# Constant rows and columns of the attention buffers: set by VectorE and by GpSimd inside the opening steps

**Trace summary.** How to read it: one execution, slowest core, us unless ns; L and a number is a source line. 1 busy time by engine, 2 the same in 40 slices (tenths; PEclk the granted TensorE clock), 3 DMA queues, 4 the chain that set the end, 5 groups by cost and what they waited for, 6 DMA issues and landing times. The chain is left out here.

```text
span 1049.9 us, 20937 instructions
## 1 busy us (share of the span) xinstructions
PE 960.6 (91%) x7428; PEld 652.0 (62%) x7428; DVE 613.3 (58%) x1890; ACT 506.7 (48%) x934; POOL 578.4 (55%) x875
## 2 busy tenths in 40 slices
PE   3489999999999999999999838999899999999993
PEld 1366777777777777777776526666556566565562
DVE  4277878787878777777877656898512222122121
ACT  0357676767676676767675437676111211111110
POOL 1545666565656565656564452565704554655645
PEclk9699999999999999999999877999999999999997
DMA  6164443535353535443544002221124354665422
GB/s 200 55 170 126 123 131 107 146 103 135 95 151 101 138 104 137 118 130 97 134 113 129 28 19 84 64 79 42 44 92 105 84 122 109 115 144 117 107 64 22
DMA packets 100830, 109.76 MB, mean 105 GB/s; under 512 B 32488, under 2 KB 87680, under 8 KB 100730
## 3 DMA queue, kind: packets, MB, share of 16 engines
q1 hardware_dynamic: 68576, 99.79, 34.0%
q0 software_dynamic: 30720, 7.92, 5.5%
q10 hardware_dynamic: 1434, 0.75, 0.3%
HBM read 70.60 MB, written 44.71 MB: 110 GB/s over the span
## 5 line engine op out<-in xcount | busy, mean ns | idle before, releaser
L688 DVE TENSOR_REDUCE score_max<-max_ring 100x1 f32<-100x361 f32 x512 | 265.7, 526 | 114.4 <-PE max_ring L1015 114.1
L538 POOL TENSOR_TENSOR q_stacked<-minus_max_T,quarter_rows_bf 32x800 bf16<-32x800 bf16 x64 | 97.1, 1518 | 182.5 <-ACT minus_max_T L879 182.5
L841 ACT ACTIVATE probs<-scores 121x800 f32<-121x800 f32 x189 | 158.0, 836 | 37.1 <-PE scores L1036 35.1
L1015 PE MATMUL max_ring<-k_stacked,q_stacked 96*100 96x361 bf16 x512 | 166.0, 329 | 2.6 <-DVE score_max L688 1.9
L1700 POOL DMA_INDIRECT out<-y,output_row x64 | 126.7, 1980 | 26.4 <-issue 26.4
L1784 ACT ACTIVATE expert_silu<-gate_psum 128x500 f32<-128x500 f32 (+1 forms) x48 | 28.1, 586 | 209.9 <-PE up_psum L1737 209.9
L1814 DVE TENSOR_TENSOR hidden<-expert_silu,up_psum 128x500 f32<-128x500 f32 (+1 forms) x48 | 32.3, 674 | 154.8 <-ACT expert_silu L1784 154.8
L1064 PE MATMUL sum_bank<-probs,v 120*32 120x100 f32 (+1 forms) x3072 | 106.4, 256 | 5.5 <-ACT probs L841 5.2
L1036 PE MATMUL scores<-q_stacked,k_stacked 128*121 128x200 bf16 x756 | 101.4, 257 | 0.0
L1064 PEld LDWEIGHTS sum_bank<-probs,v 120*32 120x32 f32 (+1 forms) x3072 | 63.6, 109 | 58.5 <-ACT probs L841 36.5
L1002 PE MATMUL ring<-wv,ctx_over_std_T 128*120 128x256 f32 (+1 forms) x384 | 97.7, 378 | 0.0
(11 more groups left out here) (205 smaller groups left out, 1704.2 us busy)
## 6 DMA issues: line engine op xcount, KB each, us to landing
k_stacked<-k_rows SPq DMA_DIRECT2D x96, 180.5 KB, 3.4
k_rows<-k_hi_and_lo SPq DMA_DIRECT2D x32, 361.0 KB, 3.0
ctx_raw<-in_ctx SPq DMA_DIRECT2D x32, 360.0 KB
q_stacked<-q_of_pairs_rows SPq DMA_DIRECT2D x96, 100.0 KB, 2.7
expert_rows_weighted<-zeros SPq DMA_DIRECT2D x16, 503.9 KB
rows<-expert_rows_weighted SPq DMA_DIRECT2D x16, 503.9 KB
q_of_pairs_rows<-q_of_pairs SPq DMA_DIRECT2D x32, 200.0 KB, 1.9
expert_gate<-in_w_gate SPq DMA_DIRECT2D x16, 352.0 KB, 5.9
```

Of the source, the lines that this page charges most:

```text
L538: nc.gpsimd.tensor_tensor(qt[b % 4][MAX, slots(k), :, :], mT[MAX, :].unsqueeze(1).to_broadcast([32, HH, LQ]) .rearrange("p (g i) q -> p g ...
L688: nc.vector.reduce_max(mx[b % 2][:, h:h + 1], mring[h % 2][0:LQ, 0:LK], axis=X).then_inc(max_emptied[h % 2], 1)
L841: nc.scalar.activation(probs[u % 2][0:KN[u % KT], :, :].rearrange("p (c h) q -> p c (h q)", c=2), score_banks(b, u)[0:KN[u % KT], :, 0:4 * ...
L1015: nc.tensor.matmul(mring[i][0:LQ, 0:LK], qt[b % 4][ALL, 2 * g + k, i, :], kt[b % 4][ALL, 2 * g + k, :], start=True, stop=True).then_inc(ma ...
```

**Starting point.**

- time, median of 3 runs: 1054.74 us (1051.41 to 1056.43)
- time of the profiled execution: 1051.6 us
- its span on the core: 1049.9 us
- TensorE busy: 960.6 us (91%)
- VectorE busy: 613.3 us (58%)
- GpSimd busy: 578.4 us (55%)
- ScalarE busy: 506.7 us (48%)

**Task.**

```python
def _L0_xattn_ref(Q, K, V, Wq, Wk, Wv, Wo, g_pre, b_pre, g_ln, b_ln):   # K = V = ctx, Q = layernorm(x)
    Qn = layernorm(Q, g_pre, b_pre)
    Kn = layernorm(K, g_pre, b_pre)
    q = (Qn @ Wq.T).reshape(B, LQ, H, DH_Q)
    k = (Kn @ Wk.T).reshape(B, LK, H, DH_Q)
    v = (V @ Wv.T).reshape(B, LK, H, DH_V)
    L = jnp.einsum('bqhd,bkhd->bhqk', q, k) / TEMP
    L = jnp.clip(L, -10000.0, 10000.0)
    A = jax.nn.softmax(L, axis=-1)
    O = jnp.einsum('bhqk,bkhd->bqhd', A, v).reshape(B, LQ, DIM_O)
    O = layernorm(O, g_ln, b_ln)
    O = O + jax.nn.gelu(O @ Wo.T, approximate=False)
    return O
x = x + jnp.tanh(g_xattn[0]) * _L0_xattn_ref(_layernorm(x), ctx_1024, ctx_1024, ...)
x = x + jnp.tanh(g_ffn[0]) * _L0_ffn_ref(_layernorm(x), ...)   # 16 experts, two for each token
```

**Modification.** VectorE fills the ones rows of key buffer t+4 at the end of each of the opening steps t = -4 to -1. GpSimd fills the ones columns of the values after its own first steps: buffer 0 after step -4, 1 after step -3, 2 and 3 after step -2. SyncE waits for a key buffer's ones just before it loads the keys of the first batch in that buffer; TensorE waits for a value buffer's ones just before the first weighted sum that reads it.

```diff
--- before.py
+++ after.py
@@ -471,12 +471,13 @@
                 def stack_k(b):
                     s, w = b % 2, b % 4
                     sp.wait_ge(k_kept[s], 16 * (b // 2 + 1))
+                    if b < 4:
+                        sp.wait_ge(kt_ones, b + 1)
                     src = k_rows[s].rearrange("(g p) (l c) -> l p g c", g=4, l=2)
                     for c in range(3):
                         sp.dma_start(kt[w][32 * c:32 * c + 32, :, :].rearrange("p (g k) t -> p g (k t)", k=KH),
                                      src[c % 2]).then_inc(kt_loaded[w], 16)
 
-                sp.wait_ge(kt_ones, 4)
                 for t in range(-3, B):
                     if has(t + 5):
 
@@ -599,15 +600,12 @@
                     if has(t - 1):
                         add_to_x(t - 1)
 
-                for s in range(4):
-                    nc.gpsimd.memset(kt[s][MAX, :, :], 1.0).then_inc(kt_ones, 1)
-                pool.wait_ge(kt_ones, 4)
-                for s in range(4):
-                    for t in range(KT):
-                        last = nc.gpsimd.memset(v[s][:, t, :, DH:2 * DH], 1.0)
-                last.then_inc(ones_set, 1)
                 for t in range(-4, B + 1):
                     step(t)
+                    for s in {-4: [0], -3: [1], -2: [2, 3]}.get(t, []):
+                        for k in range(KT):
+                            last = nc.gpsimd.memset(v[s][:, k, :, DH:2 * DH], 1.0)
+                        last.then_inc(ones_set, 1)
 
             @block.vector
             def _(dve):
@@ -808,6 +806,8 @@
                 def program(clips):
                     for t in range(-4, B + 1):
                         step(t, clips)
+                        if t < 0:
+                            nc.vector.memset(kt[t + 4][MAX, :, :], 1.0).then_inc(kt_ones, 1)
 
                 either(dve, program)
 
@@ -1056,6 +1056,8 @@
                     if u == 0:
                         wait_emptied(pe, "V0", b)
                         wait_emptied(pe, "V12", b)
+                        if b < 4:
+                            pe.wait_ge(ones_set, b + 1)
                         if b:
                             pe.wait_ge(sums_taken, b)
                     for part in range(2):
@@ -1193,8 +1195,6 @@
                         weighted(t, 5)
                     if x:
                         scores_for_max(t + 1, 15, clips)
-
-                pe.wait_ge(ones_set, 1)
 
                 def program(clips):
                     for t in range(-3, B + 1):
```

**Outcome.** About level: a run takes 0.4% less time than it did.

| | before | changed |
|---|---|---|
| median | 1052.43 us (13 runs, 1049.67 to 1056.43) | 1048.25 us (13 runs, 1045.29 to 1050.98) |
| ratio, 95% interval | | 0.996 (0.9945 to 0.9975) |
| span of the profiled execution | 1049.9 us | 1048.9 us |

The change makes the kernel 0.4% faster, 4.2 us by the medians. The profiled execution of the changed kernel, 1050.98 us, is the slowest of its 13. The predicted time of 1047.4 us lies close to the measured one, but partly because the median of before that it started from, 1054.74 us, was high: the predicted gain was 7.3 us. A gain of over 0.5%, which I held likeliest, it just misses.

A forecast was written before the change was run, and what follows sets the result against it. Before the steady part, a chain of first operations was taken to set the time, waiting for GpSimd's fills. Starting it earlier, -9.6 us, plus 2.3 for the fourth fill gave -7.3: 1047.4 us from 1054.74, range 1043.5 to 1051.5.

The forecast's parts named there:

- A gain of over 0.5%: Whole kernel: faster with chance 0.72, against 0.24 for within 0.5% and 0.04 for slower.
- The start of the chain: Opening, batch 0: GpSimd, freed of both fills, takes the statistics about when they end, 9.6 us earlier.
- strongest way to no gain: Opening: VectorE's fills and GpSimd's operations hold one another up, or fills take twice the estimate; time about 1055 us.
- Three of the four fills are free: VectorE, opening: first fill runs during batch 0's work, second and third fit idle times of 2.83 and 3.24 us.
- The fourth fill costs 2.3 us: Behind batch 0's maxima: the fill delays VectorE by about 2.3 us, which TensorE probably loses for good.
- Nothing else is lost in the opening: Opening: nothing else seems to hold the chain; the sum has only -9.6 and +2.3 us.
- The later stages follow the start: Stages after the opening only follow the start, so they should move along with the -7.3 us.

**Why the gain was smaller than predicted.**

The kernel became 0.4% faster because the chain of first operations starts 9.5 us earlier. The largest single part of the missing gain is that the last of VectorE's four fills gives 4.5 us of this back, where 2.3 us were forecast. The prediction had the right direction and the right mechanism; that term of its sum was too small, and further losses it did not have at all.

The intervals below run between the starts of ScalarE's normalisations of x, one for each batch; the two traces of the changed kernel are of two executions.

1. **The start of the chain: right.** The prediction said that GpSimd would take batch 0's statistics 9.6 us earlier with the fills out of its way. From the end of the statistics to the first normalisation the kernel before needs 11.81 us and the changed one 2.29 us: 9.52 us. With all fills on GpSimd, behind the chain, so that VectorE is idle beside it, it is 2.28 us. So the first fill on VectorE and GpSimd's operations beside it do not hold one another up, which was half of the prediction's strongest way to no gain. The other half was fills of twice the estimate, three of which would end beyond their gaps and give back 2.5 us each. A fill holds VectorE for 3.12 us, 1.2 times the estimate; and by the prediction's own rows twice the estimate, 5.2 us, overruns the two gaps of 2.83 and 3.24 us that it named by 2.4 and 2.0 us.
2. **Three of the four fills are free: right in one comparison, not in every execution.** With the fourth alone moved to GpSimd, the interval from the statistics of batch 0 to the normalisation of batch 5 was 64.77 us; with all four moved, 64.88 us. But in the changed kernel's first trace the second and the third fill ended beyond VectorE's idle times: TensorE waited 0.92 and 1.25 us for VectorE behind them (0.30 and 0.35 us in the second trace), and its clock fell behind both. So the way to no gain that the prediction named came true in part there: the interval between batches 1 and 2 is 10.52 us in this trace and 9.21 us in the other.
3. **The fourth fill costs 2.3 us: mis-sized.** This fill stands at the end of step -1, behind batch 0's last maxima. It costs 4.5 us in the opening: the interval between the normalisations of batches 3 and 4 is 19.20 us with it and 14.68 us with it alone moved to GpSimd. By the medians the move saved 2.0 us (1046.78 to 1044.78 us). This is the main cause of the smaller gain. It has two parts. First, the fill holds VectorE for 3.12 us, not 2.6: its row has 2.46 us, and 0.66 us of idle time stand ahead of it. TensorE waits 2.99 us for it. The Trainium skill, "VectorE: DVE Perf Modes", section "Zero memsets can be issued as uint32 (trn2)", says that a memset takes one cycle per element whatever the dtype; this trace agrees that two-byte elements save nothing: 3.12 us for 2888 two-byte elements is 1.08 ns each, and the fill of 1024 four-byte elements in the setup, with the 0.16 us of idle time ahead of its 0.91 us, comes to 1.04 ns. Second, behind that wait TensorE's granted clock falls to 0.50 of its full 2.4 GHz, and eight matmuls of 1.03 us take 1.87 us. With TensorE kept busy in the same wait by matmuls that nothing reads, the clock stayed at 1.00 and the interval fell from 19.20 to 17.60 us: 1.6 us of the 4.5 are the half clock, and the other 2.9 us the wait. The prediction had summed engine times and left the clock out.
4. **Nothing else is lost in the opening: wrong.** Between batches 2 and 3 (step -1) the changed kernel loses another 2.0 and 1.3 us in its two traces, and with no fill on VectorE it still loses 1.4 us. In the traces of the kernel with no fill there and of the changed kernel's second execution a fall of the clock goes with it (0.67 and 0.62 over 48 to 52 us), behind a wait of TensorE for ScalarE; in the changed kernel's first trace the longer wait was the 1.25 us for VectorE behind the third fill. That the clock alone makes this loss is read from the slower rows and not shown by a run: matmuls put into the waits there kept the clock full, but took 2.17 us themselves.
5. **The later stages follow the start: right in the attention, not shown behind it.** From batch 4 to batch 31 the lead of the changed kernel over the one before stays as it is, within 0.15 us in each of its two traces. From batch 31's normalisation to the end the two traces of the kernel before took 503.3 and 500.5 us, those of the changed kernel 504.8 and 505.3 us.

The sum, from the changed kernel's second trace: 9.52 earlier, +0.42 and -0.30 in the next two intervals, -1.29 between batches 2 and 3, with the half clock, -4.74 between batches 3 and 4, -0.01, which leaves 3.60 us (72.69 to 69.09). In its first trace the clock also fell behind the second fill, and only 0.97 us were left. The gains by the medians, 4.2 and 5.35 us in two sets of runs, are above both. Executions of one kernel differ by 3 to 8 us among themselves, so two traces do not add up to a median: this sum holds for the opening and not for the whole time.

The wait for ScalarE in step -1 is the same in the kernel before and in the changed kernel's second trace; here it is in the kernel before, then in the changed kernel's second trace (timelines of TensorE):

```profile
59.45 0.39 PE L969 MATMUL ring<-ident,x_norm 100*128 100x100 f32 x2 [1.36 <-ACT ctx_over_std L855]
```

```profile
47.02 0.39 PE L969 MATMUL ring<-ident,x_norm 100*128 100x100 f32 x2 [1.36 <-ACT ctx_over_std L855]
```

And the windows behind it, before and changed (second trace):

```profile
60.00:64.00 4.00, 3.57 (x22) 2.44 (x21) 3.99 (x11) 1.40 (x4) 0.14 (x1) 1.00 0.66 162
```

```profile
48.00:52.00 4.00, 3.57 (x16) 2.85 (x15) 3.13 (x8) 1.04 (x3) 0.00 (x0) 0.62 0.80 191
```

Idle for 1.36 us each time, the clock stays full in one and falls in the other. Why it fell in all the changed kernels whose step -1 was left as it was, and in neither trace of the kernel before, stays open. Open too is the end of the attention: from batch 31's normalisation to the fourth SiLU activation of the expert stage behind it (`shared_silu`) the two traces of before took 112.3 and 110.9 us and the six others 113.1 to 115.4 us. In both traces of the changed kernel the clock fell there (0.75 and 0.79 over 648 to 652 us), but with the fourth fill on GpSimd it was at 1.00 from 636 to 664 us, and that trace took 115.4 us. Whether the change has a part in that was not tried.

**What to carry to other kernels.**

Take work off the chain that opens a pipeline, but put it where nobody waits for the engine that takes it over: the same fill cost nothing or little in three places and 4.5 us in the fourth, where TensorE's in-order program stood waiting behind it. GpSimd had idle time for all four fills once its first chain was out, and with them there the kernel took 1043.96 us instead of 1046.78. And reckon that a new wait of TensorE can cost more than its length: here 2.9 us of waiting cost 1.6 us more at half clock, while a wait of 1.36 us left the clock full in the kernel before.

**What the hardware showed that I had not expected.**

- A fill on VectorE is longer than its row: 2.46 us in the row and 0.66 us of idle time ahead of it, in all four. On GpSimd two such fills in a row took 4.95 us and had no such idle time ahead of them.
- The clock of TensorE differs between executions of one kernel: behind the second fill the projections of batch 1 ran at a granted clock of 0.55 to 0.60 in one and at 1.00 in the other. The Trainium skill, "TensorE: Matmul & The Clock Gate", Part 1, says that the point at which the clock rises in sustained work shifts from run to run. These traces show such a difference between runs for a fall of the clock.
- The interval between batches 3 and 4 was 19.20 us in both traces of the changed kernel, and 14.46 and 14.47 us in both of the kernel before, while whole executions of one kernel differ by 3 to 8 us. So a loss of 4.5 us in one step can be read from a trace, and hardly from a single time.
